# Criss-cross attention on 8 cores: turned pixels of the row half loaded four lines ahead instead of five

## What was changed

In the last loop of SyncE's program the line of turned pixels loaded at step (g, j) is four ahead of the row that is mixed there, where it was five ahead. For g = -2 it stays at five, and the bound there ends the loads at the last line that step g = -2 may take, so that each line is loaded once. Slots, waits, sizes and all other engines' programs are the same.

```diff
@@ -289,8 +289,8 @@
                                 sp.wait_ge(out_done, g * KT + m + 1)
                                 sp.dma_start(out_blocks[:, ms, group(g)],
                                              y[:, ms, group(g)]).then_inc(out_stored, 16)
-                    line = (COLS + g + 2) * LINES + j + TURNED
-                    if line < UNITS * LINES:
+                    line = (COLS + g + 2) * LINES + j + (TURNED if g < -1 else TURNED - 1)
+                    if line < min(UNITS * LINES, (COLS + 2) * LINES if g < -1 else UNITS * LINES):
                         load_turned(line)
                     if g == 0 and j == 0:
                         load_rest(0)
```

## The program it belongs to

```python
q = jnp.einsum('bchw,oc->bohw', x, wq) + bq[None, :, None, None]
k = jnp.einsum('bchw,oc->bohw', x, wk) + bk[None, :, None, None]
v = jnp.einsum('bchw,oc->bohw', x, wv) + bv[None, :, None, None]
att_h = jax.nn.softmax(jnp.einsum('bchw,bcgw->bwhg', q, k), axis=-1)
out_h = jnp.einsum('bcgw,bwhg->bchw', v, att_h)
att_w = jax.nn.softmax(jnp.einsum('bchw,bchg->bhwg', q, k), axis=-1)
out_w = jnp.einsum('bchg,bhwg->bchw', v, att_w)
return gamma[0] * (out_h + out_w) + x
```

## The kernel as it stood

| | before |
|---|---|
| time, median of 2 runs | 586.7 us (581.3 to 592.1) |
| the profiled execution, its own time | 581.4 us |
| span of the profile (slowest core) | 579.5 us (cores 558.3 to 579.5) |
| TensorE matmul busy | 486.5 us, 84% |
| VectorE, ScalarE, GpSimd busy | 64%, 40%, 35% |
| granted TensorE clock, slowest core | 0.923 |
| HBM traffic, mean over the span | 165 GB/s (slices of 98 to 268) |
| y<-x_grp, residual load | 24 x 768 KB, median 6.1 us from issue to landing |
| x_turned<-x_pix | 172 x 192 KB, median 5.7 us |
| out<-y | 46 x 384 KB, median 2.5 us |

### One profiled run, no edit

The page is one execution under the profiler, slowest core; times in us unless marked ns, Lnnn a source line. Parts: engine busy times, 40 slices in busy tenths (PEclk is TensorE's granted clock), DMA queues, the critical chain, the costliest instruction groups (busy, mean ns, idle before and its releaser), DMA issues.

```text
span 579.5 us, 12647 instructions; the slowest of 8 cores (558.3 to 579.5 us)
## 1 busy us (share of the span) xinstructions
PE 486.5 (84%) x4896; PEld 449.2 (78%) x4896; DVE 372.7 (64%) x851; ACT 234.5 (40%) x701; POOL 200.3 (35%) x197
## 2 busy tenths in 40 slices
PE   5889889998979887788987869867887987887897
PEld 4678878887869777787886768867777877787796
DVE  4779999996987865456654544545564655665543
ACT  4667666764756423333332123322333333231210
POOL 0736666565644422222221222212222221222231
PEclk9889999998996798999888888878999888997999
DMA  7979999998785354444335543345444334555554
GB/s 199 268 160 213 239 244 244 241 226 190 213 208 147 98 162 160 115 153 157 118 121 162 164 123 108 114 149 164 143 155 135 116 122 151 164 164 164 159 167 165
DMA packets 62682, 96.50 MB, mean 167 GB/s; under 512 B 6304, under 2 KB 43680, under 8 KB 62624
## 3 DMA queue, kind: packets, MB, share of 16 engines
q1 hardware_dynamic: 62624, 95.71, 59.1%
HBM read 76.81 MB, written 18.87 MB: 165 GB/s over the span
## 4 chain that ended last, share of the span: by engine, by line
PE 45%; DMA 36%; DVE 5%; issue 4%; POOL 3%; SPq 3%; ACT 3%; DVEq 0%; POOLq 0%; ACTq 0%
PE v_ps L369 26%; DMA y<-x_grp 24%; DMA x_turned<-x_pix 7%; PE y_ps L352 7%; PE score_bank L340 4%; DVE y L597 3%; PE v_ps L352 3%; DMA x_turned_last<-x_pix 3%; POOL x_lo L665 2%; DMA arrivals<-x_cols 2%; SPq L243 2%; PE v_ps L312 2%; PE y_ps L312 2%; PE v_ps L340 1%; ACT probs_even L471 1%
## 5 line engine op out<-in xcount | busy, mean ns | idle before, releaser
L369 PE MATMUL v_ps<-y_hi,wv_hi 128*128 128x384 f32 x384 | 145.2, 378 | 63.5 <-DVE y L597 63.5
L673 POOL TENSOR_TENSOR y_lo<-y,y_hi 128x384 fp32r<-128x384 f32 x96 | 95.6, 1005 | 280.2 <-ACT y_hi L484 278.3
L484 ACT CAST y_hi<-y 128x384 fp32r<-128x384 f32 x96 | 48.3, 512 | 239.2 <-PE v_ps L369 230.9
L369 PE MATMUL v_ps<-y_lo,wv_hi 128*128 128x384 f32 x384 | 138.0, 359 | 0.0
L369 PE MATMUL v_ps<-y_hi,wv_lo 128*128 128x384 f32 x384 | 137.9, 359 | 0.0
L369 PEld LDWEIGHTS v_ps<-y_hi,wv_hi 128*128 128x128 f32 x384 | 78.6, 205 | 74.8 <-DVE y L597 70.5
L597 DVE SCALAR_TENSOR_TENSOR y<-v_ps,small,y 128x384 f32<-128x384 f32 x96 | 52.6, 610 | 83.7 <-DMA y<-x_grp 83.7
L590 DVE TENSOR_TENSOR y<-y_ps,y 128x384 f32<-128x384 f32 x96 | 76.6, 868 | 46.0 <-PE y_ps L352 45.9
L572 DVE STREAM_TRANSPOSE probs_turned_even<-probs_even 32x128 f32<-32x128 f32 x315 | 94.6, 300 | 3.9
L352 PE MATMUL y_ps<-probs_turned_even,x_turned 96*64 96x96 f32 x1760 | 82.1, 251 | 0.7 <-DVE probs_turned_even L572 0.6
L352 PEld LDWEIGHTS y_ps<-probs_turned_even,x_turned 96*64 96x64 f32 x1760 | 75.1, 139 | 8.8 <-issue 7.5
(11 more groups left out here) (66 smaller groups left out, 619.0 us busy)
## 6 DMA issues: line engine op xcount, KB each, us to landing
x_turned<-x_pix SPq DMA_DIRECT2D x172, 192.0 KB, 5.7
y<-x_grp SPq DMA_DIRECT2D x24, 768.0 KB, 6.1
out<-y SPq DMA_DIRECT2D x46, 384.0 KB, 2.5
arrivals<-x_cols SPq DMA_DIRECT2D x47, 192.0 KB, 6.5
qk<-x_cols SPq DMA_DIRECT2D x28, 192.0 KB, 6.1
x_turned_last<-x_pix SPq DMA_DIRECT2D x20, 192.0 KB, 5.5
y<-x_cols SPq DMA_DIRECT2D x12, 192.0 KB, 7.0
qk_line<-x_cols SPq DMA_DIRECT2D x9, 192.0 KB, 6.8
```

The lines of the kernel that those rows point to most:

```text
L369: mm = pe.matmul(v_ps[m][:, 0:UP], w[:, k, m * P:(m + 1) * P], ys[:, k, :], start=(k == 0 and n == 0), stop=(k == KT - 1 and n == TERMS - 1))
L484: act.copy(y_hi[:, k, :], y[:, k, group(g)]).then_inc(y_hi_done, 1)
L673: pool.tensor_tensor(y_lo[:, k, :], y[:, k, group(g)], y_hi[:, k, :].bitcast(F32), ALU.subtract)\
```

## Forecast, written ahead of the run

The prediction took the row half as bound by TensorE plus one stall per group of four rows. From 586.7 us it took off 20 x (15.9 - 12.7) = 64 us, giving 523, and with a little clock 519 us, between 506 and 541.

## Timing with the edit

Faster: a run takes 15.9% less time than it did.

The kernel after the change takes 492.4 us (median of 11 runs, 488.9 to 496.8), the kernel before 589.9 us (10 runs, 580.9 to 592.5). The ratio is 0.841, with a 95% interval of 0.8365 to 0.8455. The two profiled executions took 581.4 and 489.7 us, with spans of 579.5 and 487.8 us. The gain of the spans, 91.7 us, is what the traces have to explain; the medians lie 97.5 us apart because the profiled run of before was one of its faster ones.

A forecast was written before the change was run, and what follows sets the result against it.

The forecast's parts named there:

- the direction: Whole kernel: the change makes it faster, chance 0.96; within 2% 0.02, slower 0.02.
- the stall: Row half: the late residual load delays VectorE's output additions, so TensorE waits 63.5 us in 22 waits, about 3 us a group.
- the first group's residual: Start of the row half: the first residual load stays late after the change; no size given.
- the split of the last block of y_lo: SyncE's queue after the change: only this split holds the residual load back, about 1.5 us behind the stores.
- the old period: Row half before the change: a group took (547.56 - 228.91) / 20 = 15.9 us.
- the new period: Row half after the change: a group takes 11.2 us plus 1.5 us for the missing scores, 12.7 us.
- the late group of the old program that had no wait: End of the old program, no turned line left to load: 11.2 us from addition to addition, without scores of a further unit.
- the 64 us of the forecast: Row half: the gain of 20 groups, 20 x (15.9 - 12.7) = 64 us.
- the size of the clock: TensorE: fewer slow matmuls after pauses gain a little, 523 to 519 us; denser transfers may take that back.
- the cross-check on it: Row half: the summed gain of 64 us was set beside TensorE's 63.5 us of waits as nearly equal.
- The strongest way to slower: Row half: bursts of all cores collide at 115 GB/s, a group takes 17 us, the kernel about 609 us; slower 0.02.

## Looking back

### Why the direction and the stall were right and the time was wrong

**Main cause.** The kernel gained 92 us (between the profiled executions, 579.5 and 487.8 us long; 97.5 us between the medians) because the residual load no longer stood in SyncE's program behind a turned load that waited for the mix of the same group. With the turned loads left five ahead and only the residual load moved in front of that wait, the kernel took 492.0 us (0.842 of before), as with the change itself (492.4 us, 0.841). With the turned loads four ahead and the residual load put back to the mix, it took 578.3 us (0.988).

**Right: the stall and its removal.** The prediction said that the late residual holds VectorE's output addition, and this the four PSUM banks of TensorE's next group. TensorE's waits for these additions fell from 63.5 to 3.0 us. The forecast that the first group's residual stays late held too: the two waits that are left are one of 2.1 us behind the first group and one of 0.9 us behind the last but one.

**Wrong, without a cost: what holds the residual load back after the change.** The prediction named the split of the last block of y_lo. In the trace SyncE waited for this split at the residual loads once, for 0.2 us; the residual load followed the stores at once but for the issue of the stores themselves (1.45 us) and of one turned line (0.50 us).

**Wrong: the old period.** The prediction took 15.9 us a group before, dividing 318.7 us between two stores by 20. The first of these stores, at 228.91 us, was that of group 1; group 0 was added at 212.17 us and stored at 213.34 us, as the trace of before shows on VectorE and in SyncE's queue:

```profile
212.17 2.19 DVE L597 SCALAR_TENSOR_TENSOR y<-v_ps,small,y 128x384 f32<-128x384 f32 x4 [2.80 <-DMA y<-x_grp]
```

```profile
213.34 1.45 SPq L290 DMA_DIRECT2D out<-y  x2
```

So it was 19 periods: 16.8 us by the stores, and 16.7 us by the additions from group 0 to group 20, (546.39 - 212.17) / 20. This step lost 16 us.

**Wrong: the new period.** The prediction took the late group of the old program that had no wait, 11.2 us, and added 1.5 us for the scores it lacks. 1.5 us is the length of the eight score matmuls in a stretch of slow clock, as in the first row here, from before; the second, from after, has them at full clock:

```profile
435.20 1.48 PE L340 MATMUL score_bank<-k_line,qk_line 128*96 128x96 f32 x8
```

```profile
300.44 0.84 PE L340 MATMUL score_bank<-k_line,qk_line 128*96 128x96 f32 x8
```

They overlap the matmuls around them, so they lengthen a group by less: after the change the one group without scores took 11.3 us (453.98 to 465.31) and a steady one with them 12.0 us. With the first, longer one (13.3 us) the mean was 12.1 us, not 12.7. This step lost 12 us, and the gain between the two spans is the 64 us of the forecast plus these two terms: 64 + 16 + 12 = 92.

**Wrong: the size of the clock, and the cross-check on it.** The prediction compared its 64 us with the 63.5 us of waits, took the agreement as support, and gave the clock 4 us. The waits are only the pauses. The slow matmuls that followed them are counted as busy time, and so are in no wait. In the row half the granted clock of the slowest core went from 0.91 to 0.99 and TensorE's busy time from 274.1 to 241.9 us for the same matmuls: 32 us beside 60.5 us of waits, together 92. This is the same 92 us counted another way, as a period holds its pause and its slow matmuls alike. So the agreement of 64 with 63.5 was luck, made by the two errors above; with the right periods the sum would have stood 28 us above the waits, and shown what the clock was worth.

**The pause brings the slow clock, whoever makes it.** With the residual early and VectorE's transposes put ahead of its additions, TensorE paused 2.36 us a group; in 12 of 21 groups a stretch at the 1.2 GHz level followed, which cost 1.6 us each, and the busy time rose by 20.3 us. With a VectorE reduction added, which made pauses of nearly 4 us, the busy time rose by 47.5 us, and the row half's clock was 0.88. The Trainium skill, in TensorE: Matmul & The Clock Gate, Part 1 on the HAM clock gate, says that the engine's default is the throttled state and that its activity releases it; the trace with pauses of 2.36 us agrees, with matmuls of 384 columns starting every 0.32 us for a stretch after such a pause and every 0.17 us later on. Whether a late residual load without a pause of TensorE would cost clock too was not tried; with the change the sums close without such a term.

**The strongest way to slower did not occur.** The prediction feared that stores, one turned line and the residual would come in one burst, run at 115 GB/s and lengthen each group to 17 us. They did come within 2.5 us, but the residual landed in 5.7 us (6.1 before) and the turned lines in 4.1 us (5.7 before; medians of the whole kernel), at a mean of 196 GB/s in the row half against 143. The residual was asked for 8.8 us before its addition began (300.62 and 309.42).

### What to carry to other kernels

In a queue with one program order, look at what each wait holds up behind it: a prefetch that is one step deeper than its slots waits for the consumer, and every later load waits with it. To price a stall of TensorE add to its wait time the busy time of the slow matmuls behind it, here half as much again (32 us on 60.5 us), and take the full-speed length of a step, and of every term that is added to it, from a group that ran at a granted clock of 1.00. When a per-step saving is multiplied by a count, anchor both ends of the count to step numbers.

### What the runs showed of the hardware that was not expected

With the transposes ahead of the additions the pauses were all but alike (2.70 us once, then 2.33 to 2.40 us). They were followed by slow matmuls in 12 groups and by none in 9, so one length of pause gives two periods (16.3 and 14.7 us); what decides between them is not shown. And in the kernel after the change, with all 8 cores in the row half and TensorE busy for 241.9 of 244 us on the slowest, the granted clock of that core stayed at 0.99 and that of the others at 0.99 or 1.00. One group of the slowest core, as a window (length, busy us of PE, PEld, DVE, ACT and POOL, clock, DMA share, GB/s):

```profile
297.40:309.42 12.02, 12.02 (x122) 11.64 (x121) 9.18 (x22) 5.00 (x14) 4.01 (x4) 1.00 0.68 201
```
